# A layer of attention and binarised feed-forward: data turned by DMA instead of TensorE, signs packed two per number, and the order of the first and last stages changed

## The diff under test

Tokens and weights are turned by DMA transposes, no longer by TensorE through PSUM; V is projected with tokens on the partitions, for two heads at once (256 columns), so it needs no turn, and for heads 0 to 3 in the first stage. q and k of head 0 are projected while tokens are normed. The signs of tokens are made in small pieces during attention (GpSimd computes, ScalarE takes the sign); the sign of an even tile and 2047 times the sign of an odd tile are added into one fp16 number and stored. The signs of `fw` are made during attention, stored, and turned by DMA later. The last stage multiplies the packed signs, in three parts that stay exact in PSUM, and VectorE splits the sum into the two tokens' results. Then x, both products and the biases are added there; `s_r` is gone. The softmax weights are summed by quarters of a chunk instead of halves, and the bias columns and the LoRA factors arrive in other layouts.

```diff
-            transposes_x(0)
-            transposes_a(0)
-            for t in range(NT):
-                ffn(t, 0, 0)
-                ffn(t, 0, 1)
-                if t + 1 < NT:
-                    transposes_x(t + 1)
...
+            for j in range(4):
+                merge_A(j)
+            for t in range(NT):
+                c = t // 4
+                values_A(t)                # 16 matmuls, V of heads 0 to 3
...
+                if t % 4 == 3:
+                    project(c, 0, 32)      # q and k of head 0
@@ sync
+            def turn_x(t):
+                c = t // 4
+                sp.wait_ge(S("xnb"), t + 1)
...
+                d = xc[c % 2][:, (t % 4) * D:(t % 4 + 1) * D].rearrange("p (c n) -> p c n", n=128)
+                sp.dma_start_transpose(d, xnbf[t % 2].ap()).then_inc(S(f"ldxt{t % 4}"), 16)
+            def store_xn(t):
+                sp.wait_ge(S(f"ldxt{t % 4}"), 16 * (t // 4 + 1))
+                sp.dma_start(s_xn.ap()[t], xc[(t // 4) % 2][:, (t % 4) * D:(t % 4 + 1) * D]).then_inc(
+                    S(f"st_xn{t % 8}"), 16)
...
+            for t in range(2, NT):
+                turn_x(t)
+                store_xn(t - 1)
@@ scalar, stage one
+            def norm_x(t):
+                act.wait_ge(S("nm"), t + 1)
+                if t >= 2:
+                    act.wait_ge(S(f"ldxt{(t - 2) % 4}"), 16 * ((t - 2) // 4 + 1))
+                act.activation(xnbf[t % 2].ap(), xr[t % 4].ap(), AF.Identity, bias=nmv[:, t:t + 1],
+                               scale=rs[:, t:t + 1]).then_inc(S("xnb"), 1)
@@ gpsimd, attention: 128 pairs of pieces in 112 chunks
+                pool.tensor_scalar(p, p, nmu[:, t:t + 1], sc[:, t:t + 1], ALU.add, ALU.mult).then_inc(S("xs1"), 1)
+                pool.tensor_tensor(p, p, gb[:, 0:512], ALU.mult).then_inc(S("xg"), 1)
+                pool.tensor_tensor(p, p, gb[:, 512:1024], ALU.add).then_inc(S("xv"), 1)
...
+                pool.tensor_scalar(hi, hi, BASE, None, ALU.mult).then_inc(S("ph"), 1)
+                pool.tensor_tensor(lo, hi, lo, ALU.add).then_inc(S("pk"), 1)
@@ scalar, attention: at pairs 3 and 13 of a chunk
+                act.activation(sx[m % 2][:, (n % 2) * 512:(n % 2 + 1) * 512], xp[n % 2].ap(), AF.Sign).then_inc(S("xs"), 1)
@@ tensor, last stage: 64 slots of 48 matmuls
+            def ffn(s):
...
+                for i, (lo, hi) in enumerate(PARTS):        # ((0, 6), (6, 11), (11, 16))
...
+                    for ic in range(lo, hi):
+                        ins = pe.matmul(fbank[f % 4].ap(), aT[pp % 2][:, ic * 128:(ic + 1) * 128],
+                                        swT[hf][:, ic * 1024 + cg * 512:ic * 1024 + (cg + 1) * 512],
+                                        start=(ic == lo), stop=(ic == hi - 1), skip_group_check=True)
+            ffn(0)
+            weight_sum(LAST)
+            for s in range(NS):
+                outp(s, 0)                 # 16 matmuls
+                if s + 1 < NS:
+                    ffn(s + 1)
+                outp(s, 1)                 # 16 matmuls
@@ vector, last stage
+            def decode(s):
...
+                dve.tensor_scalar(m.ap(), fbank[f % 4].ap(), 1.0 / BASE, MAGIC, ALU.mult, ALU.add).then_inc(S("fd"), 1)
+                for i in (1, 2):
...
+                    dve.scalar_tensor_tensor(m.ap(), b, 1.0 / BASE, m.ap(), ALU.mult, ALU.add).then_inc(S("fh"), 1)
+                    dve.tensor_tensor(e.ap(), b, e.ap(), ALU.add).then_inc(S("fd"), 1)
...
+                dve.tensor_scalar(hh.ap(), m.ap(), MAGIC, None, ALU.subtract).then_inc(S("fg"), 1)
...
+                dve.scalar_tensor_tensor(e.ap(), hh.ap(), -BASE, e.ap(), ALU.mult, ALU.add).then_inc(S("fl"), 1)
...
+                dve.tensor_tensor(e.ap(), e.ap(), a, ALU.mult).then_inc(S("fv"), 1)
+                dve.tensor_tensor(m.ap(), hh.ap(), a, ALU.mult).then_inc(S("fv"), 1)
+            def out_add(s, t):
...
+                dve.tensor_tensor(xq[i % 6][:, cols], obank[k % 4], xq[i % 6][:, cols], ALU.add).then_inc(S("oe"), 1)
```

More of the change, by code:

```diff
@@ L18 @@
 MARGIN = 1.002
+BASE = 2047.0
+MAGIC = 12582912.0
+PARTS = ((0, 6), (6, 11), (11, 16))
 class Names:
@@ L31, in __call__, with __init__, __getitem__ @@
         return self.h[name]
+class Columns:
+    def __init__(self, tensor, start):
+        self.tensor = tensor
+        self.start = start
+    def __getitem__(self, key):
+        rows, cols = key
+        return self.tensor[rows, self.start + cols.start:self.start + cols.stop]
 def build_nc(T, D):
@@ L98, in build_nc @@
-    fst_st = [place(f"fws{i}", 40, F32, 4) for i in range(3)]
+    st = [place(f"st{i}", 24, F32, 4) for i in range(2)]
+    lnt = place("lnt", NT, F32, 4)
+    nmv = place("nmv", NT, F32, 4)
+    mv = place("mv", 2 * NT, F32, 4)
+    rs = place("rs", NT, F32, 4)
+    sc = place("sc", NT, F32, 4)
+    nmu = place("nmu", NT, F32, 4)
+    fst = place("fst", 32, F32, 4)
+    atm = [place(f"atm{i}", 128, BF16, 2) for i in range(2)]
+    rw = pos[0]
+    WT = [[place(f"WT{p}{s}", D, BF16, 2) for s in range(2)] for p in range(2)]
@@ L99, in build_nc @@
+    WvT = place("WvT", 2 * NIC * 256, BF16, 2)
+    rx = pos[0]
+    xc = [place(f"xc{i}", 4 * D, BF16, 2) for i in range(2)]
+    rm = pos[0]
+    wst = place("wst", D, F32, 4)
+    fwst = place("fwst", D, F32, 4)
+    wbf = place("wbf", D, BF16, 2)
     AT = place("AT", D, BF16, 2)
     BB = place("BB", D, BF16, 2)
[L101 to L105, removed]
@@ L121, in build_nc @@
[L121 to L130, removed]
@@ L131, in build_nc @@
[L131 to L140, removed]
+    rs_at = pos[0]
+    xp = [place(f"xp{i}", 512, F32, 4) for i in range(2)]
+    gb = place("gb", 1024, F32, 4)
@@ new lines, in build_nc @@
+    sx = [place(f"sx{i}", 1024, F16, 2) for i in range(2)]
+    sf = [place(f"sf{i}", 512, F16, 2) for i in range(2)]
+    bvb = place("bvb", 512, F32, 4)
+    sq = [place(f"sq{i}", 512, BF16, 2) for i in range(4)]
+    assert pos[0] - rm >= 48 * K
+    rv = pos[0]
+    kv = place("kv", 32768, BF16, 2)
+    V = [Columns(kv, 0), Columns(kv, 16384)]
+    kT = [Columns(kv, 8192), Columns(kv, 24576)]
+    qT = [Columns(kv, 12288), Columns(kv, 28672)]
+    rr_at = rv + 32 * K
+    rp = pos[0]
+    pT = [place(f"pT{i}", 4096, BF16, 2) for i in range(3)]
@@ L141, in build_nc @@
+    acc = place("acc", 2048, BF16, 2)
+    tmp = place("tmp", 2048, BF16, 2)
+    assert pos[0] - rr_at == 64 * K
+    avs = place("avs", 512, F32, 4)
     rec = place("rec", 512, F32, 4)
     ostg = [place(f"ostg{i}", 512, BF16, 2) for i in range(2)]
[L143 to L148, removed]
@@ L151, in build_nc @@
[L151 to L157, removed]
+    psm = place("psm", 512, BF16, 2)
+    xr = [place(f"xr{i}", D, F32, 4, at=rp + 8 * K * i) for i in range(4)]
+    xnbf = [place(f"xnbf{i}", D, BF16, 2, at=rp - 16 * K + 4 * K * i) for i in range(2)]
@@ L164, in build_nc, with stage, stage_sem, wb @@
     S = Names(nc)
-    NB = 64
+    blocks = [("v", 0), ("v", 1), ("v", 2), ("v", 3), ("q", 0), ("k", 0), ("q", 1), ("k", 1)]
+    NBA = len(blocks)
+    for h in range(14):
+        blocks += [("q", h + 2), ("k", h + 2)]
+        blocks += [("v", h + 4), ("o", h)] if h < 12 else [("o", 2 * h - 12), ("o", 2 * h - 11)]
+    NB = len(blocks)
+    blk = {b: j for j, b in enumerate(blocks)}
+    MAT = {"q": 0, "k": 1, "v": 2, "o": 3}
+    assert NB == 64
+    def stage(j):
+        return (wst, fwst)[j % 2] if j < NBA else wst
+    def stage_sem(j):
+        return ("ld_wf", j // 2 + 1) if j < NBA and j % 2 else ("ld_ws", j // 2 + 1 if j < NBA else j - NBA // 2 + 1)
+    def wb(j):
+        return wbfA if j < NBA and j % 2 else wbf
+    def block_chunk(j):
+        i = j - NBA
+        return 8 * (i // 4) + 2 * (i % 4)
+    def has_v(QC):
+        return 2 <= QC // NQC <= 13
+    groups = []
+    for C in range(NCH):
+        groups += [("q", C), ("k", C)]
+        if C >= NQC and has_v(C - NQC):
+            groups.append(("v", C))
+    gi = {g: i for i, g in enumerate(groups)}
+    def evicted(G):
+        n = sum(1 for k, C in groups[:G + 1] if (k == "v") == (groups[G][0] == "v"))
+        return ("vev" if groups[G][0] == "v" else "pje"), n
+    ev = [evicted(G) for G in range(len(groups))]
+    def v_visit(g, par, c):
+        return (2 * g - 2 + par) * NQC + c + NQC
+    def visit_end(C):
+        return gi[("v", C)] if ("v", C) in gi else gi[("k", C)]
+    def steps(QC):
+        out = []
+        for g in range(16):
+            if QC % NQC == 7:
+                t = 4 * (g + 1) if g < 8 else 32 + 2 * (g - 7)
+            else:
+                t = (3 if has_v(QC) else 2) * (g + 1)
+            i = t if t <= 32 else 32 + 2 * (t - 32)
+            out.append(min(i, 64 if has_v(QC) else 32))
+        return out
+    def done_at(QC, n):
+        return next(g for g, i in enumerate(steps(QC)) if i >= n)
     mcn = {}
@@ L232, in build_nc, with merges, lag_norm @@
-    LAST = H * NQC - 1
-    def half_waits(F):
-        return F - 1
+    for P in range(4):
+        mc_next(("nm", P))
```

(204 more changed lines are left out.)

1352 lines of the change are left out of this document (601 added, 751 removed).

## What the kernel has to compute

```python
xn = layernorm(x)                                   # no gamma, no beta
def lora_linear(x, W, b, B, A):                     # rank 16, scaling 0.5
    return x @ W.T + b + 0.5 * (x @ B.T) @ A.T
q, k, v = (split_heads(lora_linear(xn, W, b, B, A)) for each of q, k, v)
attn = softmax(q @ k.T * 128 ** -0.5)               # full, 4096 x 4096 per head
a1 = lora_linear(merge_heads(attn @ v), Wo, bo, Bo, Ao)
u  = layernorm(xn) * gamma + beta
a2 = (sign(u) @ sign(fw - mean(fw, axis=1)).T + fbias) * alpha
out = x + a1 + a2
```

## Baseline

| what | value |
|---|---|
| median of 2 timed runs | 4719.78 us (4670.91 and 4768.64) |
| profiled execution: its own time, its span | 4581.58 us, 4579.8 us |
| busy share of the span: TensorE, ScalarE, VectorE, GpSimd | 95%, 63%, 57%, 19% |
| matmuls and transposes on TensorE | 21632 recorded |
| stage one: norms, signs, FFN (core 0) | 0 to 712 us |
| head 0 projected | 712 to 824 us |
| attention, to the end of the last reciprocal | 824 to 4134 us |
| output projection | from about 4131 to 4580 us |
| HBM read, written | 451.99 MB, 109.05 MB |

### Its profile

One profiled execution on the slowest core, in us unless ns is written; L12 is line 12 of the kernel. 1 busy time (PEld: TensorE's weight loads), 2 busy tenths in 40 slices (PEclk: granted clock), 3 DMA queues, 4 the chain that ended last, 5 costly groups with the idle time before them and its releaser, 6 DMA issues.

```text
span 4579.8 us, 64527 instructions; the slowest of 8 cores (4567.3 to 4579.8 us)
## 1 busy us (share of the span) xinstructions
PE 4345.5 (95%) x21632; PEld 1992.3 (44%) x21984; DVE 2632.7 (57%) x2582; ACT 2884.4 (63%) x2978; POOL 856.3 (19%) x369
## 2 busy tenths in 40 slices
PE   2899899899999999999999999999999999999999
PEld 2444444344444444444444444444444444434444
DVE  5677771465666666665666665665665666672111
ACT  6544541677777777777777777777777777890000
POOL 1455551111111111111111111111111111103331
PEclk9999999999999999999999999999999999999999
DMA  6344445323222323323323323323223323216553
GB/s 193 139 165 166 149 169 170 127 98 110 107 103 100 127 98 109 113 98 109 118 103 110 108 98 114 112 103 112 106 103 114 113 98 111 111 46 215 190 184 120
DMA packets 186438, 565.23 MB, mean 123 GB/s; under 512 B 55888, under 2 KB 88656, under 8 KB 158800
## 3 DMA queue, kind: packets, MB, share of 16 engines
q1 hardware_dynamic: 175328, 527.50, 33.4%
q10 hardware_dynamic: 10800, 33.58, 1.9%
HBM read 451.99 MB, written 109.05 MB: 123 GB/s over the span
## 4 chain that ended last, share of the span: by engine, by line
PE 83%; ACT 6%; issue 5%; DVE 4%; DMA 1%; SPq 0%; POOL 0%; ACTq 0%; DVEq 0%; POOLq 0%
PE pj L575 28%; PE psA L629 18%; PE avb L646 18%; PE psA L704 10%; PE psA L538 3%; ACT pT L1109 3%; DVE st L728 2%; PE mc L519 2%; ACT abf L995 1%; PE mc L526 1%; DMA xc<-s_xn 1%; DVE tf L801 1%; PE mc L603 1%; PE mc L656 1%; PE mc L586 0%
## 5 line engine op out<-in xcount | busy, mean ns | idle before, releaser
L1109 ACT ACTIVATE pT<-psA,negc 128x1024 bf16<-128x1024 f32 x2048 | 2256.3, 1116 | 732.0 <-PE psA L629 695.7
L575 PE MATMUL pj<-xc,WT 128*128 128x512 bf16 x6144 | 1645.2, 380 | 22.7 <-DMA xc<-s_xn 19.4
L629 PE MATMUL psA<-qT,kT 128*128 128x512 bf16 x3972 | 1196.2, 380 | 39.0 <-ACT pT L1109 32.2
L646 PE MATMUL avb<-pT,vh 128*128 128x512 bf16 x3910 | 1159.6, 379 | 9.7 <-ACT pT L1109 0.4
L575 PEld LDWEIGHTS pj<-xc,WT 128*128 128x128 bf16 x6144 | 601.0, 98 | 747.3 <-issue 27.9
L885 DVE TENSOR_TENSOR tre<-pT 128x4096 bf16<-128x4096 bf16 x256 | 585.7, 2288 | 157.6 <-ACT pT L1109 157.6
L904 DVE RECIPROCAL rec<-mc 128x512 f32<-128x512 f32 x128 | 429.7, 3357 | 335.5 <-PE mc L656 333.0
L646 PEld LDWEIGHTS avb<-pT,vh 128*128 128x128 bf16 x4096 | 399.6, 98 | 488.1 <-issue 9.5
L629 PEld LDWEIGHTS psA<-qT,kT 128*128 128x128 bf16 x4096 | 358.4, 98 | 481.1 <-issue 160.8
L432 POOL TENSOR_TENSOR sq<-qT 128x512 bf16<-128x512 bf16 x128 | 132.9, 1039 | 2005.9 <-ACT qT L1072 2005.9
L814 DVE TENSOR_TENSOR wbf<-mc,wst 128x512 bf16<-128x512 f32 x232 | 159.9, 689 | 548.4 <-PE mc L519 547.7
(11 more groups left out here) (108 smaller groups left out, 2340.6 us busy)
## 6 DMA issues: line engine op xcount, KB each, us to landing
xc<-s_xn SPq DMA_DIRECT2D x128, 2048.0 KB, 7.9
xr<-x SPq DMA_DIRECT2D x32, 1024.0 KB, 5.9
s_r<-xr SPq DMA_DIRECT2D x32, 1024.0 KB, 4.1
rr<-s_r SPq DMA_DIRECT2D x32, 1024.0 KB, 5.4
out<-rr ACTq DMA_DIRECT2D x32, 1024.0 KB, 3.9
wst<-wq SPq DMA_DIRECT2D x16, 1024.0 KB, 5.0
s_xn<-xnT SPq DMA_DIRECT2D x32, 512.0 KB, 5.1
wst<-wk SPq DMA_DIRECT2D x16, 1024.0 KB, 5.4
```

Of the source, the lines that this page charges most:

```text
L575: ins = pe.matmul(pj[G % 2].ap(), WT[p][h % 2][:, ic * 128:(ic + 1) * 128], xv[:, :, ic, :], start=(ic == 0), stop=(ic == NCH - 1), skip_g ...
L629: ins = pe.matmul(psA[U % 2][:, j * 512:(j + 1) * 512], kT[h % 2][:, kt * 128:(kt + 1) * 128], qT[h % 2][:, qc * 512:(qc + 1) * 512], star ...
L646: ins = pe.matmul(avb.ap(), vh[h % 2][:, kt * 128:(kt + 1) * 128], pT[HF % 3][:, (kt % 16) * 512:(kt % 16 + 1) * 512], start=(kt == 0), st ...
L1109: act.activation(pT[HF % 3][:, (U % 8) * 1024:(U % 8 + 1) * 1024], psA[U % 2].ap(), AF.Exp, bias=negc[h % 2][:, 2:3]).then_inc(S("exd"), 1)
```

## Timing with the edit

The edit saved 6.7% of the run time.

| what | before | after |
|---|---|---|
| median of all timed runs (10 and 12) | 4628.53 us | 4284.39 us |
| ratio, 95% interval | 1 | 0.9332 (0.9318 to 0.9347) |
| profiled execution: span of the slowest core | 4579.8 us | 4266.8 us |

The kernel is 6.7% faster. The medians hold some executions in which one die's cores ran at a lower granted clock; the ratio leaves them out.

What follows compares the result with a forecast made beforehand. TensorE was taken to bound the kernel, with DMA bounding the new first stage; 290 + 3150 + 676 = 4116 us profiled beside 4580, put at 4190 us as timed, range 4080 to 4380.

Steps and rivals of the forecast that it cites:

- the sign matmuls alone: First stage: its 824 us hold 2048 sign matmuls; afterwards the stage holds 768 matmuls, 166 us; 534 us saved.
- The first stage's new time, 290 us: First stage: 32 tiles at 7.5 to 8 us each and some 40 us of start give 290 us.
- the bytes at 285 GB/s: First stage: DMA bounds it; 1 MB of x, 0.5 MB turned and 0.5 MB stored per tile take 7 us.
- 40 us of start: First stage: some 40 us before the 32 tiles, counted within the 290 us.
- Attention, forecast 3150 us: Attention falls from 3307 to 3150 us, losing 83 us of V matmuls and about 80 us of turns.
- a loss where no V is projected: Attention chunks without V: TensorE needs 21.5 us, ScalarE with the new signs about 21, so some loss there.
- The last stage, forecast 676 us: Last stage grows from 448 us to 3072 matmuls, 664 us, plus 12; TensorE sets the pace.
- 8 to 10 us per slot of 10.4: Last stage: VectorE's eleven operations take 8 to 10 us per slot of 48 matmuls, which lasts 10.4 us.
- 1.49 us for 512 columns: Last stage: three VectorE operations reading SBUF twice take up to 1.49 us beside a busy GpSimd (1024 columns took 2.979).
- the forecast added 74 us to the profile's sum: Whole kernel: earlier timed runs lay 90 to 190 us above the profiled one, so 4116 us became 4190.

## Review

### Why the prediction was right in direction and 94 us too low

The forecast was 4190 us by a sum of three stages, 290 + 3150 + 676 = 4116 us for a profiled execution. On the slowest core of the profile they measured 378, 3220 and 669 us, 4267 in all. The kernel before took 4580. The direction was forecast rightly; the sum of the stages was 151 us too low, 88 of it in the first.

**The main cause of the gain is the first stage**: 430 us shorter in the median of the cores (804 to 374 us), with 107 us more from attention, against 213 us by which the last stage grew. The product of the signs, 2048 matmuls or 442 us of TensorE, left the first stage and came back halved in the last, with two tokens' signs in one number. The forecast named the sign matmuls alone as what this stage loses. That was too simple. With seven eighths of the sign matmuls left out of the kernel before (387 us of TensorE), the first exponential came only 30 us earlier. What remained was a ring of 17.4 us per tile, where the whole kernel before needed 18.0: GpSimd multiplied by gamma and added beta (4.8 and 4.5 us), ScalarE took the sign, normed, copied turned data out of PSUM and normed a second time. The stage shrank because the making of the signs left it together with their product. That moving the ring alone would have left TensorE as the limit is not shown by a run; it is argued from TensorE's 92% busy share beside the ring. How the gain splits between the two can't be told, since each hid the other.

**The first stage's new time, 290 us, was too low by 88 on the slowest core.** This is the step that failed: the forecast let the bytes at 285 GB/s set the pace, 7.5 to 8 us per tile, and held everything else to be hidden behind them. The trace shows a lap whose links follow one another. A turn lands; TensorE makes V and projects q and k (16 us); VectorE takes V out of PSUM, and only behind that, in its order of work, come the statistics of the tile four further on; then its norm (with the statistics 6 us) and its turn (12 to 17 us). Such a lap took 34 to 41 us for four tiles, 37 in the mean, or 9.4 per tile. From the ninth norm, at 139 us, to the first exponential it took 239 us, where the forecast leaves 188: 51 of the 88 us. The other 37 stand before that norm, as 40 us of start and eight tiles make 102. There the sum had left out the weights: eight blocks of 1 MB and their turns, for one of which the first V waited 22.5 us.

Three runs bear on this. With the 32 turns replaced by plain copies of the same bytes, the lap took 27 to 28 us and the stage was 57 us shorter (317 beside 374 us in the median). A turn held SyncE's queue for 5.1 us at its issue, a copy for 0.47, and landed in 9.9 us instead of 7.0. "Advanced Engine Details and Errata" of the Trainium skill, section "X-Bar Transpose (TRN2)", says that transposing DMAs are as fast as regular ones. This kernel does not bear that out for turns from SBUF to SBUF, by the 57 us; the measurement decides. With 48 us of head 0's matmuls left out, the stage was 30 us shorter, which fits a lap that TensorE is part of. With four buffers of normed tokens instead of two, and each store one tile later, it took 23 us longer: the buffers were not what held it, and the issues of the turns, up to 21.7 us each, then filled the chain. No run changed VectorE's order, so what it alone costs is open.

**Attention, forecast 3150 us, took 3220 on the slowest core.** Its savings were sized a little low, and a wait was missed. Doubling the turns in the kernel before cost 0.68 us per chunk, where 12 turns at 0.45 / 8 each make 0.675, so their removal is worth about 80 us at most in 120 chunks. The wait: gamma and beta are loaded anew for each column piece, late in a chunk. GpSimd waits 130 us in all for these loads, ScalarE 104 us for GpSimd, and because the sign stands in line with the exponentials, TensorE waits too: of the 128 chunks 10 to 14 on each core took over 29.5 us, up to 34, instead of 25. With gamma and beta loaded once, attention fell by 84 us (3205, 3205, 3196, 3220 to 3114, 3131, 3125, 3119 us on four cores) and the fastest execution by 1.9% (4268 to 4188 us). That is 191 us less than the 3313 of the kernel before, where the forecast had 157; the first chunk, 41.2 us before and 23.8 then on the first core, has 17 of it. The forecast had looked for a loss where no V is projected, and there was little: the first two heads' ordinary chunks took 22 us, where 21.5 were reckoned for TensorE.

A second, smaller new wait stands in the last head. It took 140 to 153 us on the eight cores, 145 on the slowest, where 134 to 135 had been usual. Sixteen DMA turns of weights sit ahead of the store of an attention result in SyncE's queue:

```profile
3465.97 2.03 SPq L470
3468.05 2.51 SPq L473
3470.60 4.02 SPq L470
...
3526.68 11.81 DMA s_o<-ostg
```

They occupy it from 3466 to 3514 us, and VectorE can't reuse its output buffer until the store has landed. No run took this away; it is read from the chain only.

**The last stage, forecast 676 us, took 669.** TensorE was full (649.73 of 650 us) at full clock. Twice the sign matmuls lengthened the stage by 220 us, where 1024 matmuls at 0.216 make 221. So it is TensorE's alone, and packing two tokens' signs per number saves it that much. VectorE's part had been put at 8 to 10 us per slot of 10.4; it took 6.9 (432.6 us of 650). That term rested on a misread row: the 2.979 us of an addition of 1024 columns in stage one before is the mean of 1.23 us alone and 4.77 beside GpSimd, and its half, 1.49 us for 512 columns, is the price of neither. Nor did the last stage test that case: of the three operations with two SBUF inputs two ran while GpSimd was idle, and the third, at 0.68 us, had started first; GpSimd's addition beside it took 1.59 us instead of 1.26.

**The rest of the 94 us** is the level of the timed runs: the forecast added 74 us to the profile's sum for it, and the median came out 17.6 us above the profiled span (4284.4 and 4266.8). So the addition hid 56 of the 151 us by which the profile's sum was too low, and that was luck: it rested on two timed runs, 4671 and 4769 us, where five of the ten runs of the kernel before took 4582 to 4586.

### What to carry to other kernels

Before moving work off a full engine, ask what ring of other engines stands level behind it: taking away seven eighths of the sign matmuls alone gave 30 us; taking away the ring too, with the turns on TensorE, gave 430. Work that is hidden behind ScalarE must have its input ready a whole step ahead, for in an engine's fixed order a late 256 KB load reaches TensorE within three hand-overs. A DMA turn is to be priced by its issue as well as by its bytes, and what is needed soon should not be queued behind a row of them. Before a stage is priced by its fullest resource, follow one tile around: an engine that must empty one tile before it starts another ties all links into one lap. And a mean of a group can be that of two kinds; look at its least and greatest before halving it.

### What the runs showed of the hardware

- The issue of a DMA turn of 128x2048 bf16 from SBUF to SBUF held the queue for 1.4 to 15.5 us, median 5.1; that of a plain copy 0.47. Turns of 128x1024 from DRAM held it for 2.0 to 5.6 us, median 2.8.
- In the same 240 us (60 to 300) the kernel with turns moved 227 GB/s in 63,704 packets, 57,136 of them under 512 B, at a DMA share of 1.03; with plain copies in their place it moved 258 GB/s in 22,606 packets at 0.90.
- With four buffers, so that three turns could be under way, and the stores one tile later, the stage took 397 beside 374 us, and a turn landed after 11.1 instead of 9.9 us.
- In stage one of the changed kernel the granted clock was 0.85 (60 to 300 us). In the lap shown above the 16 matmuls that followed the wait for the turn took 5.84 us, and 16 equal ones, after 32 others without a wait, 3.45.
- A VectorE addition of 1024 columns with two SBUF inputs took 1.23 us alone and 4.77 in the mean beside GpSimd's operations of 2048 columns (twenty of each in 330 to 700 us of the kernel before). Where VectorE's operation started first, in the last stage of the changed kernel, it kept its 0.68 us and GpSimd's took 1.59 instead of 1.26.
- With most sign matmuls left out of the kernel before, TensorE was busy 40% of the time (108.00 of 270 us, 60 to 330 us) and its granted clock was 0.60 there, so mostly its lower level, 1.2 GHz. In the same run it was 0.81 in later stretches in which TensorE was full: for two heads on four cores, in the last stage on the other four. That kernel took 156 us more than the kernel before, with 387 us less of sign matmuls and 79 more of turns. Whether the idle stage caused the later stretches is open; there is one run of it. The idle stage is not needed for such a clock: four cores had 0.81 also in the run that loads gamma and beta once, whose first stage is that of the changed kernel.
- Matmuls of 256 columns with a weight load each were no slower per column than those of 512: an attention chunk with 32 of them and 96 of the other kind took 24.9 us, one with the 96 alone 21.4 to 21.8, and 32 at half of 0.216 make 3.5.
